# Far score maxima ahead of the first bias, joined score runs, and a new order of loads in a relative-position attention kernel

**Trace summary.** How to read it: one execution, slowest core, us unless ns; L and a number is a source line. 1 busy time by engine, 2 the same in 40 slices (tenths; PEclk the granted TensorE clock), 3 DMA queues, 4 the chain that set the end, 5 groups by cost and what they waited for, 6 DMA issues and landing times.

```text
span 535.7 us, 13239 instructions
## 1 busy us (share of the span) xinstructions
PE 464.6 (87%) x4878; PEld 244.0 (46%) x4878; DVE 436.7 (82%) x1126; ACT 389.4 (73%) x730; POOL 209.5 (39%) x435
## 2 busy tenths in 40 slices
PE   0788538899999998999899999999989999999566
PEld 0333213345554554545455454555545555443433
DVE  5776646898898988989899898989988899866574
ACT  0584332467898988989899998989988777888034
POOL 6810056865523644343445435244543430210030
PEclk9999555758999999999999999999999999999768
DMA  4004899799968877796879789688885620000011
GB/s 124 1 0 143 227 322 343 257 304 283 319 203 267 256 247 224 236 295 214 275 239 286 223 241 322 198 270 260 256 233 196 201 78 3 5 2 1 0 39 40
DMA packets 82282, 102.19 MB, mean 191 GB/s; under 512 B 4890, under 2 KB 78330, under 8 KB 82218
## 3 DMA queue, kind: packets, MB, share of 16 engines
q1 hardware_dynamic: 81426, 100.86, 60.5%
q10 hardware_dynamic: 792, 0.50, 0.4%
HBM read 61.52 MB, written 39.44 MB: 188 GB/s over the span
## 4 chain that ended last, share of the span: by engine, by line
PE 52%; DVE 20%; DMA 18%; issue 4%; ACT 3%; SPq 1%; POOL 1%; DVEq 0%; ACTq 0%
PE ps L1268 15%; DMA q<-max_row 13%; PE ps L1245 9%; PE ps L1254 8%; PE ps L1227 7%; DVE far_max L1033 6%; DMA qe_dram<-qe_stage 4%; DVE score_copy L1030 3%; PE ps L1151 3%; DVE bias L938 2%; PE ps L1211 2%; PE ps L1285 2%; PE ps L1127 2%; DVE bias L923 1%; PE ps L1296 1%
## 5 line engine op out<-in xcount | busy, mean ns | idle before, releaser
L812 ACT ACTIVATE probs<-ps 128x512 f32<-128x512 f32 x512 | 278.7, 614 | 48.9 <-PE ps L1254 48.6
L1227 PE MATMUL ps<-k,q 48*128 48x256 bf16 (+3 forms) x928 | 191.0, 297 | 8.8 <-DVE near_max L1030 8.0
L1030 DVE CUSTOM_DVE_ANT_0 score_copy<-ps,bias 128x512 bf16<-128x512 f32 x256 | 165.9, 684 | 27.8 <-PE ps L1227 18.5
L1033 DVE TENSOR_REDUCE far_max<-ps 128x1 f32<-128x512 f32 x256 | 174.6, 686 | 16.9 <-PE ps L1227 14.1
L1245 PEld LDWEIGHTS ps<-ident,bias 64*128 64x128 f32 x1408 | 125.1, 139 | 118.0 <-ACT probs L812 91.1
L1254 PE MATMUL ps<-q,k 51*128 51x384 bf16 (+3 forms) x896 | 174.2, 288 | 0.0
L1245 PE MATMUL ps<-ident,bias 64*128 64x64 f32 x1408 | 162.0, 233 | 12.0 <-DMA q<-max_row 10.5
L1268 PE MATMUL ps<-probs,v_all 128*32 128x512 f32 x1024 | 138.1, 612 | 1.7 <-ACT probs L812 1.6
L805 ACT COPY qe_stage<-ps 128x512 f32<-128x512 f32 x128 | 73.9, 584 | 44.2 <-PE ps L1211 28.3
L622 POOL TENSOR_SCALAR_AFFINE_SELECT bias<-bias 128x384 f32<-128x384 f32 (+1 forms) x64 | 37.0, 578 | 134.4 <-DMA bias<-qe_dram 134.3
L1227 PEld LDWEIGHTS ps<-k,q 48*128 48x128 bf16 x928 | 73.8, 96 | 23.1 <-DVE near_max L1030 13.1
(11 more groups left out here) (102 smaller groups left out, 365.6 us busy)
## 6 DMA issues: line engine op xcount, KB each, us to landing
bias<-qe_dram SPq DMA_DIRECT2D x64, 768.0 KB, 6.8
qe_dram<-qe_stage SPq DMA_DIRECT2D x64, 512.0 KB, 7.9
q<-q_rows SPq DMA_DIRECT2D x32, 192.0 KB, 7.3
k<-k_rows SPq DMA_DIRECT2D x32, 102.0 KB
bias<-in_x SPq DMA_DIRECT2D x2, 512.0 KB, 5.8
out<-bias SPq DMA_DIRECT2D x4, 256.0 KB, 2.5
q_rows<-bias SPq DMA_DIRECT2D x1, 768.0 KB, 3.6
q_rows<-late_rows SPq DMA_DIRECT2D x1, 768.0 KB, 4.7
```

Source lines behind the costliest of these rows:

```text
L812: act.activation(probs[:, 4 * (n % 2) + t, :], ps[:, from_bank, :], ACT.Exp).then_inc(t_freed, 1)
L1030: dve.tensor_tensor_reduce(score_copy[:, t, :], ps[:, from_bank, :], bias[:, s, h, qt, :], 1.0, -3.0e38, ALU.add, ALU.max, near_max[:, par ...
L1033: dve.tensor_reduce(far_max[:, par, tile:tile + 1], ps[:, from_bank, :], AX_X, ALU.max).then_inc(s_freed, 1)
L1227: yield pe.matmul(ps[:, entry[1], P * place:P * (place + count)], q_set[rows, s, h, P * qt:P * qt + P], k_set[rows, ks, variant, P * kt:P ...
```

**Timings so far.**

| what | value |
| --- | --- |
| median of 3 runs | 540.33 us (537.08 to 540.33) |
| the profiled execution: its own time | 537.84 us |
| the profiled execution: its span | 535.7 us |
| TensorE (PE) busy | 464.6 us (87%) |
| VectorE (DVE) busy | 436.7 us (82%) |
| ScalarE (ACT) busy | 389.4 us (73%) |
| GpSimd (POOL) busy | 209.5 us (39%) |
| granted TensorE clock, mean | 0.921 |
| DMA, mean rate | 191 GB/s |

**Task.**

```python
def _L0_attn_ref(x, Wq, Wk, Wv, Wo, E):
    ...
    q = q * (1.0 / hd) ** 0.5
    scores = jnp.einsum('bhqd,bhkd->bhqk', q, k)
    pos = jnp.arange(T)
    dist = jnp.clip(pos[None, :] - pos[:, None], -MAX_POS + 1, MAX_POS - 1) + MAX_POS - 1
    R = E[dist]
    bias = jnp.einsum('bhqd,kqd->bhqk', q, R)
    scores = scores + bias
    attn = jax.nn.softmax(scores, axis=-1)
    out = jnp.einsum('bhqk,bhkd->bhqd', attn, v)
    ...

def _L0_ffn_ref(x, Win, bin_, W1, b1, W2, b2, Wout, bout):
    s = jnp.einsum('btd,dm->btm', x, Win) + bin_
    h = jax.nn.relu(s[..., None] * W1 + b1)
    g = jnp.einsum('btmh,mh->btm', h, W2) + b2
    out = jnp.einsum('btm,md->btd', g, Wout) + bout
    return out
x = L0_attn_x
x = x + 0.5 * _L0_ffn_ref(_layernorm(x, axis=-1), ...)
x = x + _L0_attn_ref(_layernorm(x, axis=-1), ...)
x = x + 0.5 * _L0_ffn_ref(_layernorm(x, axis=-1), ...)
```

**Patch.** The first batch's layer norm comes ahead of the cutting of E, and one hidden unit of the first feed-forward moves from VectorE to TensorE. The far maxima of the first unit are made in a loop of their own before the slots begin, with the second batch's residual and layer norm between them; the second batch's projections are dealt out between the later score banks, and the third unit's `qe` is staged two to a slot from slot -7. Two score runs of equal length become one matmul with a strided output and strided keys (`near_tiles(0)` is reordered for this). In the queue the maxima's rows go ahead of the next units' skewed bias loads, and the `q` loads ahead of one of them; GpSimd clears, mends and cuts in another order in the first units.

```diff
--- before.py
+++ after.py
@@ -40,14 +40,14 @@
 KS = HD * len(Q_PART)
 KM = KS + 3
 
-PE_UNITS = (9, 10, 3, 9)
+PE_UNITS = (10, 10, 3, 9)
 ACT_UNITS = 4
 OWN_UNITS = tuple(INNER - n - ACT_UNITS for n in PE_UNITS)
-ACT_ORDER = ((0, 9, 1, 2, 10, 3, 4, 11, 5, 6, 12, 7, 8),
+ACT_ORDER = ((0, 10, 1, 2, 11, 3, 4, 12, 5, 6, 13, 7, 8, 9),
              (0, 10, 1, 2, 11, 3, 4, 12, 5, 6, 13, 7, 8, 9),
              (3, 4, 0, 5, 1, 6, 2),
              (0, 9, 1, 2, 10, 3, 4, 11, 5, 6, 12, 7, 8))
-DVE_ORDER = ((13, 9, 14, 10, 11, 15, 12),
+DVE_ORDER = ((14, 10, 11, 15, 12, 13),
              (14, 10, 11, 15, 12, 13),
              (7, 3, 8, 4, 9, 5, 10, 6, 11, 12, 13, 14, 15),
              (13, 9, 14, 10, 11, 15, 12))
@@ -81,6 +81,24 @@
 LATE_BANK = 7
 
 
+
+FAR = tuple((sc, t) for sc in range(QT) for t in (2, 3))
+FAR_FIRST = 6
+
+
+def staged_in(n):
+
+    if -7 <= n < -3:
+        return (Q_FIRST + 2 * (n + 7), Q_FIRST + 2 * (n + 7) + 1)
+    return (n + Q_LEAD,) if -3 <= n < SLOTS - Q_LEAD else ()
+
+
+def scored_in(n):
+
+    sc = n + S_LEAD
+    return () if not 0 <= sc < SLOTS else (0, 1) if sc < QT else (0, 1, 2, 3)
+
+
 def rings():
 
     t_at, s_at, user = {}, {}, {}
@@ -104,10 +122,12 @@
 
     for j in range(Q_FIRST):
         t_entry(("qe", j), T_EARLY)
+    for sc, t in FAR:
+        s_next(("score", sc, t))
     for n in range(-S_LEAD, SLOTS + 2):
         banks = T_EARLY if n < 0 else T_BANKS
-        if Q_FIRST <= n + Q_LEAD < SLOTS:
-            t_entry(("qe", n + Q_LEAD), banks)
+        for j in staged_in(n):
+            t_entry(("qe", j), banks)
         if n in (AT_SLOT, AT_SLOT + 1):
             t_entry(("at", n - AT_SLOT), banks)
         for t in range(4):
@@ -123,7 +143,7 @@
                         s_entry(("out", n // QT - 1), LATE_BANK)
                 if n in (AT_SLOT + 2, AT_SLOT + 3):
                     s_next(("proj", n - AT_SLOT - 2))
-            if 0 <= n + S_LEAD < SLOTS:
+            if t in scored_in(n):
                 s_next(("score", n + S_LEAD, t))
     return t_at, s_at
 
@@ -153,7 +173,7 @@
 def near_tiles(qt):
 
     if qt == 0:
-        return (3, 0, 1, 2)
+        return (2, 0, 1, 3)
     if qt == QT - 1:
         return (QT - 2, QT - 1, 4, 5)
     return (qt - 1, qt, qt + 1, qt + 2 if qt + 2 < QT else qt - 2)
@@ -175,6 +195,27 @@
         else:
             out.append([i, kt, 1, v])
     return out
+
+
+def steps_of(runs):
+
+    out, left = [], list(runs)
+    while left:
+        place, kt, count, v = left.pop(0)
+        for other in left:
+            step = other[1] - kt + QT * (other[3] - v)
+            if other[2] == count and step > 0:
+                left.remove(other)
+                out.append(((place, other[0]), kt, v, count, step))
+                break
+        else:
+            out.append(((place,), kt, v, count, 0))
+    return out
+
+
+def two_of(block, step):
+
+    return bass.AP(block.tensor, block.offset, [list(block.ap[0]), [step, 2], list(block.ap[1])])
 
 
 def score_tile(sc, t):
@@ -518,9 +559,9 @@
             for quarter in range(4):
                 store_qe(2, quarter)
 
+            max_rows(0)
             sp.wait_ge(x_new, 4)
             load_skewed(2, 0)
-            max_rows(0)
             for i in range(3):
                 sp.wait_ge(*((q_cut_by_act, i + 1) if i < 2 else (q_rest_by_pool, 2)))
                 store_q(1, i)
@@ -533,20 +574,20 @@
             for v in range(UNITS):
                 if v % 2 == 0 and 4 <= v + 2 < UNITS:
                     load_k((v + 2) // 2, 1)
+                if 1 <= v and v + 4 < UNITS:
+                    load_q(v + 4)
                 if 1 <= v and v + 2 < UNITS:
                     load_skewed(v + 2, 1)
-                if 1 <= v and v + 4 < UNITS:
-                    load_q(v + 4)
                 if v + 3 < UNITS:
                     store_qe(v + 3, 1)
                     store_qe(v + 3, 2)
                 if v % 2 == 1 and v + 3 < UNITS:
                     load_k((v + 3) // 2, 0)
+                if v + 1 < UNITS:
+                    max_rows(v + 1)
                 if v + 3 < UNITS:
                     load_skewed(v + 3, 0)
                     store_qe(v + 3, 3)
-                if v + 1 < UNITS:
-                    max_rows(v + 1)
                 if v + 4 < UNITS:
                     store_qe(v + 4, 0)
 
@@ -583,10 +624,11 @@
                 pool.tensor_tensor(x_biased[b], src, bout_all, ALU.add).then_inc(x_biased_ready, 1)
 
             rstd_of(0)
-            rstd_of(1)
             pool.wait_ge(channels_loaded, 16)
             pool.wait_ge(ident_ready, 1)
             for j in range(max(PE_UNITS)):
+                if j == 3:
+                    rstd_of(1)
                 pool.tensor_scalar(w2_diag[:, j, :], ident[:], w2_c[:, j:j + 1], None, ALU.mult).then_inc(diag_ready, 1)
             pool.wait_ge(bout_loaded, 16)
             pool.tensor_scalar(bout[:], bout[:], 0.5, None, ALU.mult).then_inc(bout_halved, 1)
@@ -659,14 +701,14 @@
 
             for quarter in range(4):
                 keep_last(0, quarter)
-            rstd_of(3)
-            for quarter in range(4):
-                keep_last(1, quarter)
             pool.wait_ge(q_stored, PARTS_STORED)
             clear_rest(0, 0)
             pool.wait_ge(k_stored, PARTS_STORED)
             pool.wait_ge(pads_written, 48)
             clear_rest(0, 1)
+            rstd_of(3)
+            for quarter in range(4):
+                keep_last(1, quarter)
             for quarter in range(4):
                 fix(0, quarter)
             pool.wait_ge(g_ready, 2)
@@ -676,10 +718,10 @@
                 clear_rest(1, half)
             for quarter in range(4):
                 fix(1, quarter)
-            rests_of_parts()
             for quarter in range(4):
                 keep_last(2, quarter)
             max_rests(0)
+            rests_of_parts()
             pool.wait_ge(x_new, 4)
             clear_rest(2, 0)
             for quarter in range(2):
@@ -692,10 +734,13 @@
             for v in range(UNITS):
                 if v + 3 < UNITS:
                     keep_last(v + 3, 1)
+
+                if v == 0:
+                    max_rests(1)
                 if v + 2 < UNITS:
                     for quarter in range(2, 4):
                         fix(v + 2, quarter)
-                if v + 1 < UNITS:
+                if 0 < v and v + 1 < UNITS:
                     max_rests(v + 1)
                 if v + 3 < UNITS:
                     for quarter in range(2, 4):
...
                 if n == -S_LEAD + 1:
                     xn_t_copy(3)
+                if n == -S_LEAD + 2:
+                    scale_q(1)
                 if n == -S_LEAD + 3:
-                    scale_q(1)
+                    shift_k(1)
                 if n == -S_LEAD + 4:
-                    shift_k(1)
                     cut(0)
-                if n == -2:
+                if n == -1:
                     cut(1)
                 if n == S_SLOT + 1:
                     s_copy(2)
@@ -975,8 +1021,14 @@
                                     ).then_inc(v_ready, 1)
 
             x1_of = [x1[:, QT * b:QT * b + QT, :] for b in range(B)]
-            moments(0, x_in[0])
-            moments(1, x_in[1])
+            layer_norm(0, x_in[0])
+            layer_norm(1, x_in[1])
+            xn_t_copy(1)
+            dve.wait_ge(channels_loaded, 16)
+            hidden_sum(0)
+            g_total(0)
+            residual(0, x1_of[0])
+            layer_norm(2, x1_of[0])
             dve.wait_ge(e_loaded, 48)
             dve.tensor_copy(e_rev[:, NE:QEW], e_rev[:, NE - 1:NE]).then_inc(e_step, 1)
             dve.wait_ge(e_step, 1)
@@ -985,6 +1037,7 @@
             dve.tensor_copy(e_part[:, 0, :], e_rel).then_inc(e_step, 1)
             dve.wait_ge(e_step, 3)
             dve.tensor_tensor(e_rest, e_rel, e_part[:, 0, :], ALU.subtract).then_inc(e_step, 1)
+            xn_t_copy(2)
             dve.wait_ge(e_step, 4)
             dve.tensor_copy(e_part[:, 1, :], e_rest).then_inc(e_step, 1)
             dve.wait_ge(e_step, 5)
@@ -995,15 +1048,6 @@
                 dve.wait_ge(e_ready, i)
                 dve.scalar_tensor_tensor(out=e_rows[:], in0=e_part[:, i, :], scalar=e_mask[:, i:i + 1], in1=e_rows[:],
                                          op0=ALU.mult, op1=ALU.add).then_inc(e_ready, 1)
-            normalised(0, x_in[0])
-            normalised(1, x_in[1])
-            xn_t_copy(1)
-            dve.wait_ge(channels_loaded, 16)
-            hidden_sum(0)
-            g_total(0)
-            residual(0, x1_of[0])
-            layer_norm(2, x1_of[0])
-            xn_t_copy(2)
             dve.wait_ge(q_scaled, 2)
             split(q_split, q32, q_rest, q_split_step)
             dve.wait_ge(k_shifted, 2)
@@ -1012,9 +1056,6 @@
             hidden_sum(1)
             g_total(1)
             place_v(0)
-            residual(1, x1_of[1])
-            layer_norm(3, x1_of[1])
-
             def score_max(sc, t):
```

(84 more changed lines are left out.)

**Estimate beforehand.** With TensorE's wait for the rows gone, ScalarE and VectorE (21.03 and 21.13 us busy of 24.00) were taken to bound the loop's units. 3 + 9 + 11 = 23 us off 540.3 gave 518 us, between 508 and 532.

**Outcome.** The kernel now needs 3.5% more time.

The kernel became slower: 559.99 us (558.27 to 560.80, 4 runs) against 540.33 us (537.08 to 545.00, 4 runs), a ratio of 1.0353 with a 95% interval of 1.0272 to 1.0433. The profiled execution spans 556.2 us against 535.7.

What follows compares the result with a forecast made beforehand.

Steps and rivals of the forecast that it cites:

- the start's: Before the loop: 3 us from the first layer norm and feed-forward plus 9 us from the far maxima.
- The loop: 11 us off: At 14 unit borders: issuing the maxima's rows before the next bias loads removes nearly all of TensorE's 1.05 us waits, 11 us.
- The other side: Loop start: later bias and second batch's stores queue behind first maxima, stalling it; rows land no faster; 541 us; slower 0.04.
- The first feed-forward: Start: first layer norm moved ahead of cutting E, one more hidden unit on TensorE; 3 us off.
- The far maxima: First unit: 16 far maxima taken before the bias comes; 9 us off the 28.8 until its row maximum.
- The joined score runs: Loop: two score runs in one matmul shorten TensorE, but ScalarE and VectorE then hold the unit; nothing added.

**Why the prediction was wrong.**

**The main cause.** The change took away a wait of about 1 us at each unit's end and made a longer one at every second. In the SyncE queue it put two small transfers (the rows of the next unit's maxima, which that unit's first exponents need, and a later unit's `q`) ahead of large bias loads. The load of the second bias half for the unit after next then landed later, and GpSimd, which by its program mends that bias before it cuts the next unit's maxima into parts, held the maxima back. TensorE stood for them five times, 16.6 us in all and up to 3.7 at once, the granted clock fell behind the pause, and five of the eleven units from the second to the twelfth took 27 to 29 us where they had taken 23 to 24. With nothing but GpSimd's order turned round in the changed kernel, from mending first to cutting first, it took 527.76 us instead of 559.99, and the eleven units 22.5 or 22.6 us each.

**Where the forecast went.** A span 23 us shorter was forecast, and it grew by 20.5, so the two lie 43.5 us apart. Of these, 26.9 are the loop's (11 us off were forecast, 15.9 on were measured in its eleven units), 14.2 the start's (12 off were forecast, 2.2 on were measured at the first unit's end), and 2.4 lie behind.

**The loop: 11 us off was the step that failed.** The prediction counted 11 us over 14 borders, from a wait of 1.05 us at each. The wait itself did vanish, and without the new one the gain is there: with GpSimd's order mended, eleven units take 247.9 us instead of 260.1, so 12.2 us less. What failed is the step that, with this wait gone, the work of ScalarE and VectorE comes next and nothing else lengthens the unit. What came next was a load for a later unit, and GpSimd, an engine 39% busy. The row that could have told was in the trace of before: in one unit GpSimd, done with the mending, waited only 0.56 us for the row maximum before it cut it, so the mending had half a microsecond to spare there. In the five units that became long it had 0.48 to 2.83 us, in the others 3.83 to 5.64. The prediction read the wait that ends last and not the one just behind it. What holds the unit at 22.5 us in the mended kernel wasn't tested: TensorE is busy for 22.43 of them, VectorE for 21.00 and ScalarE for 20.89.

**The other side was named, but with too small a price.** The strongest way to a slower kernel was said to be bias that comes late and stalls the loop at its start, for 541 us. Late bias it was, but in every second unit from the third to the eleventh, not at the loop's start, and through an engine's program order.

**The two orders of the queue act together.** With the rows put back behind the bias load, the changed kernel had even units of 22.7 to 23.7 us from the third to the eleventh and the old wait for the rows again, and took 543.24 us, for 541.47 of the kernel before on the same chip; the `q` load ahead of the bias does no harm there. With the `q` load put back instead, and the rows early, it took 547.02 us, and TensorE waited 10.7 us at five borders for `q`. Early rows alone in the kernel before gave 544.40 us, a ratio of 1.0032 (0.9986 to 1.0077). Early rows with GpSimd's order mended, but the old place of the `q` load, gave 543.73 us. In these runs the gain came only with all three: early rows, `q` ahead of the bias, and the maxima ahead of the mending. That these three suffice without the rest of the change is not shown, as no run puts just them into the kernel before.

**The first feed-forward: right.** The prediction counted 3 us for the first layer norm ahead of the cutting of E and one more hidden unit on TensorE. The first batch's splitting of `q` on VectorE, which follows both, begins at 42.85 for 46.05, so 3.2 us earlier.

**The far maxima: the stretch was sized right, the end was not.** The prediction counted 9 us off the 28.8 us between the first near maximum and the unit's row maximum. That stretch became 20.4 us (83.81 to 104.25), so 8.4 us shorter. But it begins 4.0 us later than before: GpSimd starts to mend the first bias at 81.26 instead of 77.26. Its program copies the second unit's last bias column first, before as after, and the staged rows for that now come late, as TensorE makes far scores between them and waits 2.61 and 2.04 us for VectorE to free their banks. GpSimd's timeline before (the mending):

```profile
77.26 0.53 POOL L622 TENSOR_SCALAR_AFFINE_SELECT bias<-bias 128x384 f32<-128x384 f32 x1
```

And after (the longest wait of that copying, and the mending):

```profile
78.56 0.19 POOL L650 COPY q_last<-qe_stage 128x4 f32<-128x4 f32 x1 [3.44 <-ACT qe_stage L850]
...
81.26 0.53 POOL L664 TENSOR_SCALAR_AFFINE_SELECT bias<-bias 128x384 f32<-128x384 f32 x1
```

So the 3.2 us of the first feed-forward were lost there and 4.0 more. What the shorter stretch left, 4.4 us at the row maximum, was lost in the first unit: ScalarE stood 6.74 us before a staging buffer whose store was issued behind the second batch's last parts, and the unit's output was copied at 146.23 for 144.05. Of the 12 us that the prediction saw in the start, none reached the first unit's end. Making these parts earlier (with GpSimd's order mended) cut that wait to 2.79 us and gave 523.47 us for 527.76; what holds the rest of that wait stays open.

**The joined score runs: rightly counted as nothing, as far as the runs show.** There are 704 score matmuls for 928, but their busy time is 192.4 us for 191.0 (187.9 with GpSimd's order mended), and the short units are 22.5 us with either number.

**What to carry to other kernels.**

Before you take a wait away, look at every wait that ends shortly before it, on engines that are hardly busy too, and ask in what order each of them runs its program: an engine whose program puts the two in the wrong order, as GpSimd's did here, hands the lateness of a load that nobody needs yet to a result that is needed now. Where transfers share a queue, moving a small one forward can be paid by those it passes; follow the passed one to the engine that waits for it and see how much it has to spare. If a change of order loses, undo its parts singly before giving it up: here the two orders of the queue had to stand together, and a third, on another engine, turned 3.5% lost into 2.3% gained.

**What the runs showed of the hardware.**

Small loads issued behind large ones of the same queue landed late. A load of 12 KB took 5.95 us in the kernel before, issued right behind a bias load of 768 KB for each head and a store of 512 KB, and a `q` load of 192 KB took 8.26 us behind bias loads in the kernel with early rows and mended GpSimd order:

```profile
158.68 5.95 DMA q<-max_row
```

The Trainium skill, in "DMA: Bandwidth & Descriptors", section "Queues, rings and completion order", says that each DMA engine takes the descriptors of a ring in order and that a transfer's count is raised only after the engine's earlier writes. These two landings agree with it; no run here puts the small loads on another queue.

A pause of TensorE cost more than its length here: behind 2.92 us of waiting, with 2.08 us of work in 5 us, the granted clock averaged 0.66 over the next 5 us, and eight weighing matmuls that take 0.99 us together in the chain of a short unit took 1.55 us there. That unit was 4.45 us longer than the next (26.98 for 22.53); how much of the 1.5 us beyond the pause is the clock's no run separates.
